# Routed experts of a decoder layer: blocks of 256 rows instead of 128, weights stationary, weights split per block

## What was changed

The loop goes over 71 blocks (16384 / 256 + 7) of 256 rows, loaded as two rows on each partition. The gate and up weights are stationary and 256 turned tokens move, which takes 48 matmuls of 256 columns; the product comes out with the hidden channels on the partitions, so that it is not turned. Each block splits its expert's gate and up weights again (ScalarE the high part, VectorE the low part, 2 x 1024 columns each), into one of two buffers, one block ahead. The once-only split of these 16 chunks goes away. The low part of h moves from VectorE to GpSimd, whose queue also holds the indirect adds; an extra ScalarE copy makes the high part from SBUF. Down works as before, in two groups of 12 matmuls, placed between the second gate and the second up group of the next block.

```diff
-TILES = TOKENS * TOP_K // P + EXPERTS - 1
+SUBS = 2
+WINDOW = SUBS * P
+TILES = TOKENS * TOP_K // WINDOW + EXPERTS - 1
...
-        w_gu = at("w_gu", 0, [P, EXPERTS, 2, 2, KM, D_FF], F32R)
+        w_gu = at("w_gu", 0, [P, EXPERTS, 2, KM * D_FF])
+        w_split = at("w_split", 64, [P, 2, 2, 2, KM * D_FF], F32R)
...
# GpSimd
+            def rest_h(i, r, part):
+                pool.wait_ge(e_h_high_ready, 2 * i + part + 1)
+                nc.gpsimd.tensor_tensor(by_chunk(he_T[:, r, 1], part), h[:, part], by_chunk(he_T[:, r, 0], part).bitcast(F32),
+                                        ALU.subtract).then_inc(e_h_T_ready, 1)
+            def tile(i, r, f):
+                if not is_at(i, 0):
+                    rest_h(i - 1, 1 - r, 1)
+                rest_h(i, r, 0)
+                if not is_at(i, 0):
+                    for s in range(SUBS):
+                        add(i - 1, 1 - r, s)
+                if f is not None and r == 1:
+                    half_root(f)
...
# ScalarE
+            def w_high(i, r, m):
+                e = act.value_load(owner[0:1, bass.ds(i, 1)], min_val=0, max_val=EXPERTS - 1)
...
+                    act.wait_ge(e_up_done, 2 * (i - 1))
+                nc.scalar.activation(w_split[:, r, 0, m].unsqueeze(1), w_gu[:, bass.ds(e, 1), m], ACT.Copy
+                                     ).then_inc(w_high_ready, 1)
+            def high_h(i, r, part):
+                act.wait_ge(e_h_ready, 2 * i + part + 1)
...
+                nc.scalar.activation(by_chunk(he_T[:, r, 0], part), h[:, part], ACT.Copy).then_inc(e_h_high_ready, 1)
+            def tile(i, r, f):
+                ahead = not is_at(i, LAST_TILE)
+                if ahead:
+                    w_high(i + 1, 1 - r, 0)
+                if not is_at(i, 0):
+                    high_h(i - 1, 1 - r, 1)
+                silu(i, 0)
...
+                if ahead:
+                    w_high(i + 1, 1 - r, 1)
+                    turn_x(i + 1, 1 - r)
+                high_h(i, r, 0)
...
+                silu(i, 1)
+                if f is not None and r == 0 and not is_at(f, 0):
+                    normalise_half(f - 1)
...
# VectorE
+            def w_low(i, r, m):
...
+                nc.vector.tensor_tensor(w_split[:, r, 1, m].unsqueeze(1), w_gu[:, bass.ds(e, 1), m],
+                                        w_split[:, r, 0, m].unsqueeze(1).bitcast(F32), ALU.subtract
+                                        ).then_inc(w_split_ready, 1)
+            def tile(i, r, f):
+                ahead = not is_at(i, LAST_TILE)
+                if not is_at(i, 0):
+                    times_up(i - 1, 1)
+                if ahead:
+                    w_low(i + 1, 1 - r, 0)
+                times_up(i, 0)
...
+                if f is not None and r == 1:
+                    add_half(f)
+                if ahead:
+                    w_low(i + 1, 1 - r, 1)
+                    turn_x(i + 1, 1 - r)
...
+                rows(i, r)
+                if f is not None and r == 1:
+                    half_moments(f)
+                if not is_at(i, 0):
+                    weigh(i - 1, 1 - r)
...
# TensorE
-            def turn_h(i, r):
...
-                for k in range(KF):
-                    op = nc.tensor.transpose(ps_h[:, k], h[:, k * P:(k + 1) * P], ident)
...
+            def project_e(r, m, dst, part):
+                for c in (2 * part, 2 * part + 1):
+                    for n, (w_part, x_part, k) in enumerate(PASSES):
+                        op = nc.tensor.matmul(dst[:, part, c % 2 * WINDOW:(c % 2 + 1) * WINDOW],
+                                              w_split[:, r, w_part, m, k * D_FF + c * P:k * D_FF + (c + 1) * P],
+                                              xe_T[:, r, x_part, k], start=(n == 0), stop=(n == len(PASSES) - 1))
+                return op
...
+            def tile(i, r, f):
+                gate(i, r, 0)
+                up(i, r, 0)
+                if not is_at(i, LAST_TILE):
+                    turn_x(i + 1, 1 - r)
+                gate(i, r, 1)
+                if not is_at(i, 0):
+                    down_tile(i - 1, 1 - r)
+                up(i, r, 1)
```

More of the change, by code:

```diff
@@ L73 @@
 PLAN_COLS = sum(PLAN_WIDTHS.values())
[L74 removed]
+REGION = TOKENS + WINDOW
 def plan_part(name):
@@ L90, in plan_table @@
     e, tile = np.arange(EXPERTS), np.arange(SLOT_TILES)
-    rows = {"KEY": np.tile(EXPERTS - e, GS), "RUN": REGION * e + P, "LESS": REGION * e + 1, "ONES": np.ones(P),
-            "ROW": P * tile + 2 * P, "TILE": tile}
+    rows = {"KEY": np.tile(EXPERTS - e, GS), "RUN": REGION * e + WINDOW, "LESS": REGION * e + 1, "ONES": np.ones(P),
+            "ROW": WINDOW * tile + 2 * WINDOW, "TILE": tile}
     return np.concatenate([rows[n] for n in PLAN_WIDTHS if n != "BIAS"]).astype(np.float32)
@@ L1883, in decoder_back @@
         w_down_s_loaded = sem("w_down_s_loaded")
-        raw_loaded = [sem(f"raw_loaded_{b}") for b in range(3)]
+        w_gu_loaded = sem("w_gu_loaded")
         const_ready = sem("const_ready")
@@ L1995, in early, with by_chunk, in_duos, in_tiles @@
             return isinstance(g, int) and g < 2
[L1997 to L2038, removed]
+        def by_chunk(a, part):
+            return a[:, 2 * part:2 * part + 2].rearrange("p c t -> p (c t)")
+        def in_duos(eng, body):
+            body(0, 2)
+            body(1, 2)
+            with eng.Fori(2, BEHIND) as duo:
+                body(duo, 2)
+            body(BEHIND, 2, 0)
+            with eng.Fori(BEHIND + 1, LAST_TILE // 2) as duo:
+                body(duo, 2, duo - BEHIND)
+            body(LAST_TILE // 2, 1, HALVES - ENDS_LATE)
+        def in_tiles(eng, tile):
+            def body(duo, count, f=None):
+                for r in range(count):
+                    tile(2 * duo + r, r, f)
+            in_duos(eng, body)
         def per_seq(a):
@@ L2148, in store_half @@
                 sp.dma_start(d["out_half"][f], half_sum).then_inc(half_stored, 16)
[L2150 to L2161, removed]
@@ L2163, in _, with load_half @@
-            in_quads(sp, body)
+            def load_half(f):
+                if not is_at(f, 0):
+                    sp.wait_ge(half_sum_ready, f)
+                for s in range(SUBS):
+                    sp.wait_ge(added[s], 16 * (2 * f + HELD + 1))
+                sp.sem_inc(sp_passed, 1)
+                for dst, src in ((half_in, "acc_half"), (half_more, "more_half")):
+                    sp.dma_start(dst, d[src][f]).then_inc(half_loaded, 16)
+            def tile(i, r, f):
+                if f is not None and r == 0 and not is_at(i, LAST_TILE):
+                    load_half(f)
+                if not (isinstance(i, int) and i + 2 >= TILES):
+                    load(i + 2, r, i)
+                if f is not None and r == 0 and not is_at(f, 0):
+                    store_half(f - 1)
@@ L2165, in load_end @@
+            in_tiles(sp, tile)
             def load_end(src, dst, n):
[L2166 to L2170, removed]
+                sp.dma_start(dst[n], d[src][HALVES - ENDS_LATE + n]).then_inc(end_loaded[n], 16)
+            sp.wait_ge(e_up_done, 2 * TILES)
+            for s in range(SUBS):
+                sp.wait_ge(added[s], 16 * (4 * (GROUPS - 2) + HELD + 1))
@@ L2254, in end_root @@
                                         ).then_inc(end_rstd_ready, 1)
-            def body(quad, last, f=None):
-                for r in range(LAST if last else 4):
-                    if f is not None and r == 2:
-                        half_root(f)
-                    add(4 * quad + r, r)
-            in_quads(pool, body)
+            def tile(i, r, f):
[3 more added lines that the diff above has]
+                if not is_at(i, 0):
+                    for s in range(SUBS):
+                        add(i - 1, 1 - r, s)
+                if f is not None and r == 1:
+                    half_root(f)
+            in_tiles(pool, tile)
+            rest_h(LAST_TILE, 0, 1)
+            for s in range(SUBS):
+                add(LAST_TILE, 0, s)
             for n in range(3):
@@ L2386, in normalise_half @@
                                          bias=half_bias[:, s:s + 1]).then_inc(half_out_ready, 1)
-            def half(f, r, last):
-                if r == 3:
-                    normalise_half(f)
-            in_tiles(act, turn_x, up, turn_h, no_tile, half_after=half)
-            normalise_half(HALVES - 4)
+            def tile(i, r, f):
[5 more added lines that the diff above has]
+                silu(i, 0)
+                if is_at(i, 0):
+                    w_down_high(7)
+                if ahead:
+                    w_high(i + 1, 1 - r, 1)
+                    turn_x(i + 1, 1 - r)
+                high_h(i, r, 0)
+                if is_at(i, 0):
+                    w_down_high(6)
+                silu(i, 1)
+                if f is not None and r == 0 and not is_at(f, 0):
+                    normalise_half(f - 1)
+            act.wait_ge(tiles_placed, PLACED)
+            act.wait_ge(w_gu_loaded, 16 * CHUNKS)
```

(103 more changed lines are left out.)

289 lines of the change are left out of this document (88 added, 201 removed).

## The program it belongs to

```python
probs = sigmoid(einsum('bsh,eh->bse', x, router_w) + routing_bias)
scores, indices = top_k(probs, 2)
scores = scores / sum(scores)
w[t, e] = scores of the two chosen experts, else 0
g = silu(einsum('th,ehi->tei', xf, gate_w))        # 8192 tokens, 256 -> 512
u = einsum('th,ehi->tei', xf, up_w)
combined = einsum('tei,eih,te->th', g * u, down_w, w)
out = layernorm(x + shared + combined)
```

## The kernel as it stood

| what | value |
|---|---|
| time, median of 3 (lowest to highest) | 1750.81 us (1749.97 to 1752.34) |
| profiled execution: span on the core | 1750.3 us |
| TensorE busy over the span | 1679.8 us (96%) |
| VectorE / ScalarE / GpSimd busy | 68% / 46% / 41% |
| loop in its steady part, 1084.2 to 1731.0 us | TensorE 645.5 of 646.8 us busy, VectorE 374.6, ScalarE 236.6, GpSimd 233.0; granted clock 1.00 |
| 1057.5 to 1084.2 us (the loop starts) | TensorE 18.5 of 26.7 us busy, clock 0.81 |
| 1731.0 to 1750.3 us (the end) | TensorE 1.7 of 19.3 us busy, clock 0.64 |
| VectorE in a tile: h times up / low part of h / weighing / low part of x | 688 / 692 / 484 / 411 ns |
| ScalarE in a tile: silu / high part of h / high part of x | 598 / 598 / 382 ns |
| GpSimd in a tile: one indirect add | 1545 to 1582 ns |
| DMA, mean of the span | 136 GB/s |

### Profiler output for the unedited kernel

How to read it: one execution, slowest core, us unless ns; L and a number is a source line. 1 busy time by engine, 2 the same in 40 slices (tenths; PEclk the granted TensorE clock), 3 DMA queues, 4 the chain that set the end, 5 groups by cost and what they waited for, 6 DMA issues and landing times.

```text
span 1750.3 us, 36549 instructions
## 1 busy us (share of the span) xinstructions
PE 1679.8 (96%) x9684; PEld 1435.8 (82%) x9685; DVE 1187.9 (68%) x2738; ACT 801.6 (46%) x1501; POOL 724.6 (41%) x692
## 2 busy tenths in 40 slices
PE   7999987999989999999999998999999999999995
PEld 6777756899977888888888876888888888888884
DVE  7888867878876766766766776555555555556554
ACT  6788876777733332232232253333333333333332
POOL 2111125878852553453453361333333333333333
PEclk9999998999999999999999998999999999999998
DMA  4555566899943323323323254334454445444444
GB/s 148 187 187 187 187 220 190 253 268 263 289 168 135 123 87 110 122 83 113 116 86 115 99 176 136 56 67 92 91 109 92 92 92 106 95 92 92 98 103 106
DMA packets 156301, 237.54 MB, mean 136 GB/s; under 512 B 41856, under 2 KB 120896, under 8 KB 148048
## 3 DMA queue, kind: packets, MB, share of 16 engines
q1 hardware_dynamic: 130656, 201.29, 36.3%
q0 software_dynamic: 25584, 35.54, 11.6%
HBM read 131.11 MB, written 105.64 MB: 135 GB/s over the span
## 4 chain that ended last, share of the span: by engine, by line
PE 66%; DVE 1%; DMA 1%; issue 1%; ACT 0%; POOL 0%; SPq 0%; DVEq 0%; POOLq 0%
PE block_banks L3044 21%; PE block_banks L3066 11%; PE block_banks L2941 6%; PE block_banks L2927 5%; PE block_banks L2918 5%; PE block_banks L2844 5%; PE block_banks L3055 3%; PE block_banks L2862 2%; PE block_banks L2873 2%; PE block_banks L3032 2%; PE block_banks L2881 2%; PE block_banks L2832 1%; PE block_banks L2898 1%; DMA back_w_down<-in_down_w 0%; PE block_banks L2907 0%
## 5 line engine op out<-in xcount | busy, mean ns | idle before, releaser
L3044 PE MATMUL block_banks<-back_w_gu,back_xe_T 128*128 x1620 | 414.6, 405 | 4.4 <-DVE back_xe_T L2729 4.4
L3044 PEld LDWEIGHTS block_banks<-back_w_gu,back_xe_T 128*128 128x128 f32 x1620 | 298.7, 190 | 64.8 <-issue 5.0
L3066 PE MATMUL block_banks<-back_w_down,back_he_T 128*128 x1620 | 225.6, 288 | 3.2 <-DVE back_w_down L2416 1.7
L3066 PEld LDWEIGHTS block_banks<-back_w_down,back_he_T 128*128 128x128 f32 x1620 | 200.9, 188 | 3.9 <-issue 3.8
L2234 POOL DMA_INDIRECT more<-back_y,back_token x67 | 103.5, 1545 | 215.9 <-DVE back_y L2757 201.4
L2197 POOL DMA_INDIRECT sorted<-back_x,back_slot x128 | 135.1, 1055 | 132.7 <-DVE back_slot L2543 83.7
L1570 PE MATMUL block_banks<-front_xn_T,front_w_in_parts 128*128 128x512 f32 x768 | 184.7, 395 | 2.5 <-DVE front_xn_T L1341 1.1
L2234 POOL DMA_INDIRECT acc<-back_y,back_token x68 | 107.6, 1582 | 184.3 <-DVE back_y L2757 167.0
L1570 PEld LDWEIGHTS block_banks<-front_xn_T,front_w_in_parts 128*128 128x128 f32 x768 | 141.3, 188 | 39.3 <-DVE front_conv L1334 7.5
L2374 ACT ACTIVATE back_he_T<-block_banks 128x512 fp32r<-128x512 f32 x135 | 80.8, 598 | 201.5 <-PE block_banks L3055 201.5
L1334 DVE SCALAR_TENSOR_TENSOR front_conv<-block_banks,front_conv_wb,front_conv 128x508 f32<-128x508 f32 (+2 forms) x192 | 140.8, 740 | 33.0 <-ACT front_conv L1118 28.4
(11 more groups left out here) (280 smaller groups left out, 3125.4 us busy)
## 6 DMA issues: line engine op xcount, KB each, us to landing
back_xe<-sorted SPq DMA_DIRECT2D x135, 136.0 KB, 2.5
gate_T<-front_gate_T SPq DMA_DIRECT2D x16, 1024.0 KB, 4.8
xc_T<-front_xc_T SPq DMA_DIRECT2D x16, 1024.0 KB, 5.7
front_xc_in<-xc_T SPq DMA_DIRECT2D x16, 1024.0 KB, 7.5
front_gate_in<-gate_T SPq DMA_DIRECT2D x16, 1024.0 KB, 6.3
front_c_rep<-c_parts SPq DMA_DIRECT2D x128, 64.0 KB, 5.6
front_rows_in<-in_x SPq DMA_DIRECT2D x16, 512.0 KB, 8.1
x<-front_x SPq DMA_DIRECT2D x16, 512.0 KB, 3.1
```

The lines of the kernel that those rows point to most:

```text
L3044: op = nc.tensor.matmul(dst[:, r % 2], xe_T[:, x_part, k], w_gu[:, bass.ds(e, 1), m, w_part, k], start=(n == 0), stop=(n == len(PASSES) - 1))
L3066: op = nc.tensor.matmul(ps_y[:, 0:D_MODEL], he_T[:, h_part, k], w_down[:, bass.ds(e, 1), w_part, k], start=(n == 0), stop=(n == len(DOWN_P ...
```

## On the chip

Run time went up by 1.4%.

| kernel | median us | lowest to highest | ratio to the kernel before, 95% interval |
|---|---|---|---|
| before | 1751.05 | 1749.97 to 1752.34 | |
| changed | 1775.68 | 1770.39 to 1778.74 (4 runs) | 1.0143 (1.013 to 1.0157) |

The change makes the kernel 1.4% slower. The profiled execution, whose own time is 1770.39 us, has a span of 1768.6 us; it is the fastest of the four, so its trace shows 18.3 us of a loss of 24.6 (spans of 1768.6 and 1750.3 us).

A forecast was written before the change was run, and what follows sets the result against it. The prediction took TensorE to bound the loop and summed 1750.8 - 14 (loop) + 4 (waits) + 1.5 (end) - 1.5 (start) to about 1741 us, 8 times in 10 between 1733 and 1758.

The forecast's parts named there:

- TensorE's work per block: Loop: 48 matmuls 5.76 us, down and turns make a block 9.06; 71 blocks 643 us against 657, 14 less.
- The step that failed: GpSimd's queue before down: second remainder ends at 3.2 us into the next block, near 4.7 with a root; waits 4 us.
- The other terms of the sum: Ends of the loop: last down twice as long, about 1.5 us more; start without once-only weight split, 1 or 2 less.
- The rival: Silu, product, high part, GpSimd remainder end 0.3 us late at down in all 71 blocks: 21 us, 1758 us; slower overall 0.18.

The follow-up runs named there:

- both edits: The changed kernel with the rows weighed before the moments and the root moved behind the next block's two remainders: 1786.67 us, ratio 1.02 to the kernel before.

## Afterwards

### Why the prediction was wrong

The prediction was 1741 us, a little faster than the kernel before; the changed kernel takes 1775.7 us.

**TensorE's work per block: right.** The prediction had 48 matmuls of 256 columns at 5.76 us and a block at 9.06 us, 14 us less in the loop. The trace shows 5.84 and 9.07 us in the part of the loop that does not wait; that the block fits to 0.01 us is in part luck, as down took 2.88 us instead of 3.02 and the turns 0.35 instead of 0.28. The gain is there: with the waits taken away (the variance's root left out of the loop, and the rows weighed before the moments) the kernel took 1739.8 us, against 1749.8 for the kernel before beside it, and 1775.7 for the changed kernel. So the main cause of the slowdown is that TensorE waits at the down product for the low part of h, the remainder, which the change gave to GpSimd: 29 waits and 27.6 us of idle time in the profiled execution, which cost 38 us with what hangs on them.

**The step that failed: the time at which GpSimd ends the remainder.** The prediction counted GpSimd's queue through, had the second remainder done at 4.7 us into the next block, about when TensorE wants it, and took 4 us for all such waits. In the trace it is done at 5.4 us (1411.14, in a block whose first gate group starts at 1405.73), and TensorE wants it at 4.75 us. Three things were mis-sized or missed:

- The adds begin later than the data are ready. The first add starts 0.86 us after the weighed rows, the second 1.86 us after the first, where 1.55 us for each, back to back, had been counted. With the root's two operations behind them, 6.6 us pass from the weighed rows (1404.54) to the remainder's end.
- The cost of missing by a little. A wait shown as 0.76 us costs 1.03: two blocks, one with the wait, take 19.17 us from down to down, where two without take 18.14. The down group starts 0.92 us late and takes 2.97 us instead of 2.88. Where the wait was 1.82 us it cost 2.08, five times. After two of these five the granted clock fell to 0.5 to 0.6 for a few us, that is to the lower of its levels, and the down group took 4.6 us instead of 3.1, 2.9 us more for the two. From the down group at 1183.46 to that at 1738.02 us, 57 blocks, the loop takes 38 us longer than at its steady pace, where 4 were forecast.
- GpSimd and VectorE block each other. The prediction added up each engine's own work. But the remainder takes 1.25 to 1.28 us when no VectorE operation with two inputs from SBUF is under way as it starts, and 1.73 in the mean (from the end of the row before); VectorE's row weights, which stand ahead of the weighed rows, take 0.66 us instead of the 0.22 that they take where GpSimd has no remainders. The adds are held up too: in the changed kernel and in three of its variants (root later; both edits; no root) 85 adds take over 1.7 us instead of 1.55, and each of the 85 starts in the middle of a VectorE split and ends 1.42 to 1.45 us after it. This is what made the five waits of 1.82 us. In most of these meetings the one that starts second ends as if it had begun when the first was over.

The Trainium skill, in the page "SBUF — State Buffer", section "SBUF: two separate sides", says that a VectorE instruction with two SBUF inputs and a GpSimd one that reads SBUF share a pair of ports under an exclusive lock, and that the one that starts first keeps it for the whole instruction. The traces agree that the two exclude each other: a bias of two values was held for 3.47 us, and a split of 1.23 us took 3.87, both until a pair of remainders on GpSimd was over. That is two instructions and not one, and the bias of 3.47 us has a row that starts 0.37 us ahead of the remainder's. In the changed kernel VectorE's bias did get in between two remainders (1.12 us). What decides between these is not shown. VectorE's product of h with up, which has one input in PSUM, stayed at 0.69 us throughout.

**The other terms of the sum** are small beside this. The loop starts up faster: before, the first gate group and the last lie 663.7 us apart, 11.1 more than 134 tiles of 4.87; in the changed kernel the steps up to 1077.5 us take 19.4 us, 5.6 more than at the steady pace. That is 5.5 us less. From the last up group to the end are 26.0 us instead of 22.6, where the prediction had 1.5 more; in them is one more wait for a remainder, of 3.49 us. TensorE's first gate matmul starts 3.1 us earlier than before (1058.1 against 1061.2), but this is not shown to come from the change: in the profiled executions of the six variants it starts between 1059.5 and 1064.2, behind a part that they share with the changed kernel. 1750.3 - 14 + 38 - 5.5 - 3.1 + 3.4 is 1769.1; the span is 1768.6. The median is 5.3 us above the profiled execution's own time, and no trace shows those 5.3.

**What showed that the order matters as much as the amount.** Weighing the rows before the moments, with the same work, brought 18.0 us (1757.7). Leaving the root out alone brought 5.6 (1770.1), both together 35.9 (1739.8). Moving the root behind the remainders, which was meant to take 1.6 us off the path to the remainder, cost 28.6 us (1804.3): GpSimd then started its pair of remainders just before VectorE's split or half sum, so that the weighed rows came late, which made the adds and the next remainder late. That VectorE is too full is not the cause: between 1190 and 1700 us it is busy for 374 of 510 us in the changed kernel, and for 389 in the one without root and with the weighing first, where the waits are gone. Moving the low part of h back to VectorE does not help either: the kernel took 1771.3 us, with runs from 1756.6 to 1780.3, the wait for GpSimd gone and others, for the root, for an add's landing and for the loaded rows, in its place.

**The rival.** The prediction named this chain as its strongest way to the other side, with 0.3 us lost in each of 71 blocks and 1758 us. The chain was the right one; it struck 29 blocks and not 71, with 1.03 us and more in each, so that it cost 38 us and not 21.

What stays open: how much of the 38 us the exclusion alone makes, as no run had the same queues without it, and why the execution time of the variant with the low part on VectorE spreads over 24 us. An estimate of its least share, from the rows: the five long waits cost 1.05 us more each than the others, 5.3 us, and the two groups at the lower clock that followed them 2.9, together 8 us.

### What to carry to other kernels

When TensorE is full and work moves to another engine, write down that engine's queue in order for the fullest iteration, with the start delays from the trace, and ask at what time its last item ends; a busy share of 56%, as GpSimd had here, says nothing about it. Add VectorE's two-input operations from SBUF to GpSimd's time and the reverse, indirect adds included if they start during such an operation: the two are one resource for such work. And an order in which a helper engine just makes it is not stable: with the root left out, the same loop waited in nearly every block for 220 us and then ran for 105 us without a wait, so test a reordering by a run before building on it.

### What the runs showed of the hardware

Splitting a fp32r product in two halves of 256 moving columns costs TensorE almost nothing: 120 ns a matmul with a weight load for each, against 238 for 512 columns. GpSimd's subtraction of 128x512 fp32 took 1.25 to 1.29 us undisturbed, VectorE's 0.68. The exclusion between them shows in row durations: in the changed kernel's timeline the remainder took 1.29 us at 1074 us, where it started first and VectorE's row weights were held instead (1.03 us for 0.22 of work), and 2.02 at 1401 us, where the split had started 0.36 us ahead:

```profile
1074.54 1.29 POOL L2205 TENSOR_TENSOR back_he_T<-back_h,back_he_T 128x512 fp32r<-128x512 f32 x1 [2.00 <-ACT back_he_T L2333]
...
1074.83 1.03 DVE L2691 SCALAR_TENSOR_TENSOR back_w_row<-back_columns,back_skipped,back_xe 128x2 f32<-128x2 f32 x1 [0.16 <-issue]
...
1401.01 1.21 DVE L2680 TENSOR_TENSOR back_w_split<-back_w_gu,back_w_split 128x1024 fp32r<-128x1024 f32 x1
...
1401.37 2.02 POOL L2205 TENSOR_TENSOR back_he_T<-back_h,back_he_T 128x512 fp32r<-128x512 f32 x1 [0.82 <-ACT back_he_T L2333]
```

The two operations of the root hold GpSimd for about 1.1 us beyond the add ahead of them, for two values on each partition.

A GpSimd row can begin before the row ahead of it ends, and then shows too much: with the root later, two remainders in a row show 1.85 us each and 3.09 us together, as the first of the two began 0.5 us before the add's row ended and the second 0.6 us before the first one's.
